# A decoder layer's self-attention: key projection dealt anew, key copies on VectorE, a fifth tile of turned probabilities

**Profiler page.** How to read it: one execution, slowest core, us unless ns; L and a number is a source line. 1 busy time by engine, 2 the same in 40 slices (tenths; PEclk the granted TensorE clock), 3 DMA queues, 4 the chain that set the end, 5 groups by cost and what they waited for, 6 DMA issues and landing times.

```text
span 939.5 us, 15939 instructions
## 1 busy us (share of the span) xinstructions
PE 914.8 (97%) x4668; PEld 750.3 (80%) x4668; DVE 619.0 (66%) x2139; ACT 554.7 (59%) x1676; POOL 524.5 (56%) x503
## 2 busy tenths in 40 slices
PE   9999999998999999999999999999999999999996
PEld 6877777766688878888888888888877888888885
DVE  4655666666447565747656575675888898777656
ACT  4239888888545655655556565475566445555535
POOL 0526666645167465556556546554256498877513
PEclk9999999999999999999999999999999999999999
DMA  7697666653132232422424324142322233321102
GB/s 245 178 245 161 152 149 141 150 129 125 40 102 62 85 118 85 146 85 62 139 80 130 85 77 154 51 146 63 106 103 91 89 135 135 111 103 57 46 0 90
DMA packets 95669, 104.53 MB, mean 111 GB/s; under 512 B 6497, under 2 KB 70113, under 8 KB 94561
## 3 DMA queue, kind: packets, MB, share of 16 engines
q1 hardware_dynamic: 95424, 103.26, 37.8%
q10 hardware_dynamic: 160, 0.26, 0.1%
HBM read 90.92 MB, written 12.58 MB: 110 GB/s over the span
## 4 chain that ended last, share of the span: by engine, by line
PE 73%; DVE 8%; issue 6%; ACT 5%; POOL 4%; DMA 3%; SPq 1%; POOLq 0%; DVEq 0%; ACTq 0%
PE bank L659 14%; PE bank L661 13%; PE bank L660 13%; PE bank L931 5%; PE bank L993 4%; PE bank L990 4%; PE bank L992 4%; PE bank L1151 3%; PE bank L1149 3%; PE bank L1150 3%; ACT prob L1265 3%; PE bank L941 2%; POOL prob L1673 2%; PE bank L814 2%; DVE prob L2063 1%
## 5 line engine op out<-in xcount | busy, mean ns | idle before, releaser
L1673 POOL TENSOR_TENSOR prob<-prob,rinv 128x512 f32<-128x512 f32 x128 | 140.5, 1098 | 251.3 <-DVE rinv L2071 251.2
L1265 ACT ACTIVATE prob<-prob,nmax 128x128 f32<-128x128 f32 x512 | 198.5, 397 | 24.0 <-DVE nmax L2063 24.0
L2063 DVE CUSTOM_DVE_ANT_0 prob<-bank,consts 128x128 f32<-128x128 f32 x512 | 117.7, 286 | 51.0 <-issue 50.9
L659 PE MATMUL bank<-wd_h,aT_h 128*128 128x512 f32 x256 | 101.0, 395 | 3.8 <-DVE aT_l L2229 3.1
L2236 DVE TENSOR_TENSOR xs<-bank,xs 128x512 f32<-128x512 f32 x64 | 44.0, 688 | 85.6 <-PE bank L661 85.6
L1265 ACT ACTIVATION_READ_ACCUMULATOR prob<-prob,nmax 128x1 f32 x512 | 99.9, 195 | 0.0
L660 PE MATMUL bank<-wd_l,aT_h 128*128 128x512 f32 x256 | 99.7, 390 | 0.0
L661 PE MATMUL bank<-wd_h,aT_l 128*128 128x512 f32 x256 | 99.7, 389 | 0.0
L1351 ACT ACTIVATE aT_h<-bank 128x512 fp32r<-128x512 f32 x64 | 38.1, 595 | 85.3 <-PE bank L661 83.5
L2229 DVE TENSOR_TENSOR aT_l<-bank,aT_h 128x512 fp32r<-128x512 f32 x64 | 44.0, 687 | 38.3 <-ACT aT_h L1351 36.0
L931 PE MATMUL bank<-kT,qc 128*128 128x128 f32 x512 | 67.4, 275 | 0.0
(11 more groups left out here) (222 smaller groups left out, 2637.7 us busy)
## 6 DMA issues: line engine op xcount, KB each, us to landing
cw<-fw_dram SPq DMA_DIRECT2D x56, 192.0 KB, 2.8
cm<-fm_dram SPq DMA_DIRECT2D x56, 192.0 KB, 3.1
fw<-fw_dram SPq DMA_DIRECT2D x21, 512.0 KB, 3.9
fm<-fm_dram SPq DMA_DIRECT2D x21, 512.0 KB, 4.8
qS<-q_scratch SPq DMA_DIRECT2D x32, 256.0 KB, 4.7
wd_r<-wd_dram SPq DMA_DIRECT2D x32, 256.0 KB, 4.9
wraw<-wq_dram SPq DMA_DIRECT2D x12, 512.0 KB, 4.6
v_scratch<-v_st SPq DMA_DIRECT2D x16, 256.0 KB, 3.2
```

What stands on the lines that cost most here:

```text
L659: pe.matmul(out, lh, rh, start=first, stop=False)
L1265: a = act.activation(prob[:, i, e, :], prob[:, i, e, :], ACT.Exp, bias=nmax[:, i, e:e + 1], scale=-1.0, accum_out=rsum[:, i, e:e + 1])
L1673: pool.tensor_tensor(prob[:, i], prob[:, i], bcast(rinv[:, i, :], P, True), ALU.mult)\
L2063: m = dve.tensor_tensor_reduce(prob[:, i, e, :], score_bank[:, bass.ts(e, P)], cmask, -scale, 3.4e38, ALU.add, ALU.min, nmax[:, i, e:e + 1])
```

**Old kernel.**

| what | before |
|---|---|
| median of three runs | 940.03 us (939.55 to 940.66) |
| the profiled execution | 941.41 us, its span 939.5 us |
| TensorE matmul busy | 914.8 us, 97% |
| VectorE busy | 619.0 us, 66% |
| ScalarE busy | 554.7 us, 59% |
| GpSimd busy | 524.5 us, 56% |
| TensorE's share of the chain that ended last | 73% |

**Reference program.**

```python
# x, ctx: 8 sequences of 128 tokens, 512 wide, float32
def attn(x, w_qkv, w_o):                     # self-attention: 32 heads of 16, 8 key/value heads
    q, k, v = split(x @ w_qkv)               # 512, 128 and 128 columns
    q, k = rope(q), rope(k)
    p = softmax(mask(q @ k.T * 0.25))        # per head, causal
    return heads(p @ v) @ w_o
def xattn(q, c, Wq, Wk, Wv, Wd):             # cross-attention: 32 query heads, 8 key heads of 128
    Q, K, V = q @ Wq.T, c @ Wk.T, c @ Wv.T
    p = softmax(mask(Q @ K.T * 128 ** -0.5))
    return heads(p @ V) @ Wd.T
x = layernorm(x + attn(x, w_qkv, w_o))
x = layernorm(x + xattn(x, ctx, Wq, Wk, Wv, Wd))
x = layernorm(x + ffn(x))                    # silu-gated, 1792 inner
```

**Modification.** The 60 key parts that lie in the eight iterations follow a table, `KEY_COUNT[b][g]`: 9 in iteration 0, 7 in each of 1 to 5, 13 in iteration 6 and 3 in iteration 7; before, there were 10, then 8 in each of 1 to 6, and 2. Halves 13 and 14 use PSUM banks 0 and 1 instead of 7. VectorE copies the key halves, in the slot behind the one in which a half ended, and ahead of the row maxima where more parts follow. The split key weights have two buffers, and GpSimd splits the last head's too. The turned probabilities rotate through five tiles instead of four. In iterations 0 to 5, from slot 2 on, VectorE takes the reciprocals ahead of the row maxima.

```diff
--- before.py
+++ after.py
@@ -113,6 +113,7 @@
                 qS1 = sb("qS1", [P, 16, P], F32R, r1)
                 v_tok = sb("v_tok", [P, 2, P], F32, r1)
                 v_two = sb("v_two", [P, NG, 2, HD], F32, r1)
+                pT4 = sb("pT4", [P, DM], F32, r1)
             with ExitStack() as r1:
                 with ExitStack() as r6:
                     wq_h = sb("wq_h", [P, NE, KT, P], F32R, r6)
@@ -161,7 +162,10 @@
                 pT = sb("pT", [P, NE, DM], F32, r3)
                 oT_h = sb("oT_h", [P, NE, P], F32R, r3)
                 oT_l = sb("oT_l", [P, NE, P], F32R, r3)
-                wo_r = sb("wo_r", [P, 2, DM], F32, r3)
+                with ExitStack() as r4:
+                    wo_r = sb("wo_r", [P, 2, DM], F32, r4)
+                wk_h1 = sb("wk_h1", [P, KT, P], F32R, r3)
+                wk_l1 = sb("wk_l1", [P, KT, P], F32R, r3)
                 bd1 = sb("bd1", [P, NG, 2, P], F32R, r3)
                 bd0 = sb("bd0", [P, NG, 2, P], F32R, r3)
                 qS0 = sb("qS0", [P, 16, P], F32R, r3)
@@ -174,8 +178,9 @@
                 q_tok = sb("q_tok", [P, DM], F32, r3)
                 k_tok = sb("k_tok", [P, P], F32, r3)
                 wk_r = sb("wk_r", [P, KT, P], F32, r3)
-                wk_h = sb("wk_h", [P, KT, P], F32R, r3)
-                wk_l = sb("wk_l", [P, KT, P], F32R, r3)
+                wk_h0 = sb("wk_h0", [P, KT, P], F32R, r3)
+                wk_l0 = sb("wk_l0", [P, KT, P], F32R, r3)
+                wk_h, wk_l = (wk_h0, wk_h1), (wk_l0, wk_l1)
                 qk_h = sb("qk_h", [P, 5, P], F32R, r3)
                 qk_l = sb("qk_l", [P, 5, P], F32R, r3)
             with ExitStack() as r3:
@@ -416,6 +421,33 @@
         SUMMED, MEASURED = (0, 1, 2, 4, 5), (3, 6, 7)
         MEAN_ORDER = (0, 1, 2, 4, 3, 5)
 
+
+
+        KEY_COUNT = ((2, 1, 1, 0, 1, 3, 0, 1), (1, 2, 0, 0, 1, 2, 0, 1), (1, 1, 0, 0, 1, 1, 0, 3),
+                     (1, 1, 0, 0, 1, 2, 0, 2), (1, 1, 0, 0, 1, 3, 0, 1), (1, 2, 0, 0, 1, 2, 0, 1),
+                     (1, 1, 2, 2, 2, 2, 2, 1), (1, 1, 1, 0, 0, 0, 0, 0))
+
+        def parts_of_slot(b, g):
+
+            first = KT + sum(sum(c) for c in KEY_COUNT[:b]) + sum(KEY_COUNT[b][:g])
+            return [divmod(i, KT) for i in range(first, first + KEY_COUNT[b][g])]
+
+        def half_ended(b, g):
+
+            ended = [n for n, k in parts_of_slot(b, g) if k == KT - 1]
+            return ended[0] if ended else None
+
+
+        def key_weights(w, g):
+            return w[(g - 1) % 2 if g else 0][:, :, :]
+
+
+        def key_bank(n):
+            return {13: 0, 14: 1}.get(n, 7)
+
+        def prob_tile(s):
+            return pT4[:, :] if s % 5 == 4 else pT[:, s % 5, :]
+
         def value_bank(t):
 
             return t if t < 8 else t - 6 if t < 14 else t - 10
@@ -695,18 +727,19 @@
                         mm.then_inc(v_ready, 1)
             pe.wait_ge(ctx_h_ready, 2 * KT)
             pe.wait_ge(ctx_l_ready, 2 * KT)
-            def key_part(g, h, k):
-
+            def key_part(n, k):
+
+                g, h = n // 2, n % 2
                 if k == 0:
                     pe.wait_ge(wk_h_ready, g + 1)
                     pe.wait_ge(wk_l_ready, g + 1)
-                    if h == 1:
-                        pe.wait_ge(k_copied, 2 * g + 1)
-                    elif g == 0:
+                    if n == 0:
                         pe.wait_ge(v_copied, 14)
+                    elif n in (13, 14):
+                        pe.wait_ge(qk_l_ready, 2 * NB - 14 + n)
                     else:
-                        pe.wait_ge(k_copied, 2 * g)
-                mm = split_product(bank[7][:, :], wk_h[:, k, :], wk_l[:, k, :],
+                        pe.wait_ge(k_copied, 13 if n == 15 else n)
+                mm = split_product(bank[key_bank(n)][:, :], key_weights(wk_h, g)[:, k, :], key_weights(wk_l, g)[:, k, :],
                                    cT_h[h][:, k, :], cT_l[h][:, k, :], k == 0, k == KT - 1)
                 if k == KT - 1:
                     mm.then_inc(k_done, 1)
@@ -733,7 +766,10 @@
 
                 if b == 0:
                     pe.wait_ge(k_done, 2 * NG - 1)
+                    pe.wait_ge(k_copied, 2 * NG - 2)
                     pe.wait_ge(qk_l_ready, 2 * NB)
+                if b == 1:
+                    pe.wait_ge(k_copied, 2 * NG - 1)
                 if b >= 2:
                     pe.wait_ge(xnT_l_ready, b - 1)
                 turn_rows(b, XN_BANK[b], b + 1, xnT_turned)
@@ -826,7 +862,7 @@
                 v = v_two[:, :, :, :].rearrange("p g a d -> p (g a d)")
                 for j in range(4):
                     at = 2 * HD * (4 * q + j) - HD * q
-                    mm = pe.matmul(bank[6][32 * j:32 * j + 32, :], v[:, at:at + 2 * HD], pT[:, j, :],
+                    mm = pe.matmul(bank[6][32 * j:32 * j + 32, :], v[:, at:at + 2 * HD], prob_tile(8 * b + 4 * q + j),
                                    start=(q == 0), stop=(q == 1), skip_group_check=True)
                 mm.then_inc(pv_ready, 1)
 
@@ -838,9 +874,6 @@
                                        e == 0, e == NE - 1)
                 if hi == NE:
                     mm.then_inc(oT_used, 1)
-
-            KEY_PARTS = {4: ((0, 0),), 5: ((0, 1), (0, 2), (0, 3)), 7: ((1, 0), (1, 1))}
-            LAST_KEY_PARTS = {3: ((0, 0),), 5: ((0, 1), (0, 2)), 6: ((0, 3),), 7: ((1, 0), (1, 1))}
 
             def self_iteration(b):
                 first, last = b == 0, b == NB - 1
@@ -862,11 +895,8 @@
                         self_out(b - 1, 2, NE)
                     if g == 4:
                         self_values(b, 0)
-                    if first:
-                        for k in {0: (0, 1), 1: (2,), 2: (3,)}.get(g, ()):
-                            key_part(0, 1, k)
-                    elif g < 2:
-                        key_part(b, 1, 2 + g)
+                    for n, k in parts_of_slot(b, g) if g < 4 else ():
+                        key_part(n, k)
                     if b + 2 < NB:
                         if g == 2:
                             project_q(b + 2, 0, 1)
@@ -875,9 +905,8 @@
                         if g == 6:
                             project_kv(b + 2)
                             turn_queries(b + 2)
-                    if not last:
-                        for h, k in (KEY_PARTS if b + 2 < NB else LAST_KEY_PARTS).get(g, ()):
-                            key_part(b + 1, h, k)
+                    for n, k in parts_of_slot(b, g) if g >= 4 else ():
+                        key_part(n, k)
                     if last:
                         for i in {0: (0,), 1: (1, 2), 2: (3,)}.get(g, ()):
                             early_rows(i)
@@ -907,7 +936,7 @@
             turn_queries(1)
             value_tile(15)
             for k in range(KT):
-                key_part(0, 0, k)
+                key_part(0, k)
             for b in range(NB):
                 self_iteration(b)
             early_q_tile(2, 2, KT)
@@ -1198,10 +1227,6 @@
                 act.wait_ge(ctx_in[k], 16 * (h + 1))
                 act.activation(cT_h[h][:, k, :], cT_r[:, k, :], ACT.Copy).then_inc(ctx_h_ready, 1)
 
-            def key_out(g, h):
-                act.wait_ge(k_done, 2 * g + h + 1)
-                act.activation(kT[:, g, bass.ts(h, 512)], bank[7][:, :], ACT.Copy).then_inc(k_copied, 1)
-
             def v_round(g, h):
                 act.wait_ge(v_in[h], 16 * (g + 1))
                 if counted(8 * (g - 1) + 4 * h + 4):
@@ -1272,9 +1297,9 @@
                 if s == 0:
                     for i in range(4):
                         act.wait_ge(v_out[i], 64)
-                if counted(2 * b + g // 4):
-                    act.wait_ge(pv_ready, 2 * b + g // 4)
-                act.activation(pT[:, g % 4, :], bank[4 + g % 2][:, :], ACT.Copy).then_inc(pT_copied, 1)
+                if s >= 5:
+                    act.wait_ge(pv_ready, (s - 5) // 4 + 1)
+                act.activation(prob_tile(s), bank[4 + g % 2][:, :], ACT.Copy).then_inc(pT_copied, 1)
 
             def heads_round(b):
                 act.wait_ge(pv_ready, 2 * b + 2)
@@ -1298,12 +1323,8 @@
                     if last and g == 7:
                         q_out(0, 1, True, 1)
                     self_turned(b, g)
-                    if g == (3 if first else 2):
-                        key_out(b, 1)
                     if first and g in (4, 5):
                         wo_round(g - 2)
-                    if g == 6 and not last:
-                        key_out(b + 1, 0)
                     if last:
                         for i in {0: (0,), 1: (1, 2), 2: (3,)}.get(g, ()):
                             xn_round(i)
@@ -1322,7 +1343,6 @@
             qk_round(0, 1)
             exps(0, 0)
             qk_round(1, 0)
-            key_out(0, 0)
             for b in range(NB):
                 self_iteration(b)
             q_out(0, 2, True)
@@ -1682,9 +1702,13 @@
 
             def wk_round(g):
                 pool.wait_ge(wk_in, 16 * (g + 1))
-                if g > 0:
```

(36 more changed lines are left out.)

**After the run.** Change in run time: +0.4%.

| | before | after |
|---|---|---|
| median of six runs | 940.38 us (939.55 to 941.45) | 943.84 us (943.58 to 944.88) |
| ratio, 95% interval | | 1.004 (1.003 to 1.005) |
| the profiled execution | 941.41 us, span 939.5 us | 944.88 us, span 943.0 us |
| start of the last value product of the self-attention | 241.28 us | 245.79 us |

A forecast was written before the change was run, and what follows sets the result against it. TensorE was taken to bound the kernel where the change acts; 4.1 us from six moved parts and 1.5 us from waits in iterations 0 to 5 made about 5.5 us, so 934.5 us, range 931.5 to 938.0.

The forecast's parts named there:

- Reciprocals ahead of the maxima start GpSimd earlier: Iterations 0 to 5: early reciprocals start GpSimd earlier, helping gain 1.5 us of the 3 us of waits there.
- Six parts leave iterations where TensorE has no room: Self-attention: six key parts of 0.69 us leave iterations where TensorE has no room, 4.1 us gained.
- Iteration 6 takes five parts more and stays unchanged within 1 us: Iteration 6: five more parts, 3.5 us, fill about that much TensorE waiting, so its length stays within 1 us.
- The fifth tile and the copies off ScalarE feed the waits that remain: Iterations 0 to 5: ScalarE, freed of 12.2 us waiting and key copies, helps gain 1.5 us of 3 us of waits.
- The stages behind pass it on: Stages after the self-attention: bound by TensorE, they should pass on the gain of about 5.5 us.
- The way to the other side: Key copies and early reciprocals delay maxima about 0.7 us in two slots per iteration; iteration 6 grows 3.5; 943 us; slower 0.06.

The follow-up runs named there:

- the old deal and the late weights: Changed kernel with reciprocals behind the maxima and key parts dealt as before, last head's weights split by GpSimd only in slots 2 and 3: 941.40 us.

**Why the prediction was wrong.**

A gain of about 5.5 us was forecast, and the kernel became 3.5 us slower (943.84 for 940.38 us). The main cause is the reciprocals ahead of the row maxima: alone in the kernel before they take it from 940.8 to 945.7 us, and on top of the key copies and the fifth tile from 939.3 to 943.6 us. The new deal of the key parts costs 3.0 to 3.2 us on the same base (939.3 to 942.5 us); by the timelines somewhat under half of it lies in iterations 6 and 7, to which the parts go, and the rest in iterations 0 to 5, which they leave. The copies and the fifth tile by themselves make the kernel 1.3 us faster. In brackets, the difference from the kernel before in the same rounds (940.4 to 940.8 us):

| | reciprocals behind | reciprocals ahead |
|---|---|---|
| parts dealt as before | 939.31 us (-1.3) | 943.63 us (+3.1) |
| parts dealt anew | 942.52 us (+1.7) | 943.84 us (+3.5), the change |

The two costs do not add up. Where this can be followed, one delay covers the other: slot 7 of iteration 2, with three parts for two in the new deal, and slot 0 of iteration 3 take 5.21 us together with neither, 5.42 with the new deal, 5.82 with the early reciprocals and 5.82 with both. It was followed in this pair of slots only.

**Reciprocals ahead of the maxima start GpSimd earlier, as part of 1.5 us gained: wrong, they cost 4.3 us on that base.** GpSimd gains when the exponentials are ready as VectorE comes by; when they are not, VectorE waits with the next maxima behind it, and ScalarE needs those for its next exponentials. The changed kernel in iteration 3 (start us, us, instruction):

```profile
138.91 0.40 ACT L1290 ACTIVATE prob<-prob,nmax 128x128 f32<-128x128 f32 x1 [0.28 <-DVE nmax L2087]
...
139.91 0.40 PE L838 MATMUL bank<-bd,qS 128*128 128x256 f32 x2
...
140.09 0.39 ACT L1290 ACTIVATE prob<-prob,nmax 128x128 f32<-128x128 f32 x1
...
140.60 0.18 DVE L2095 RECIPROCAL rinv<-rsum 128x4 f32<-128x4 f32 x1 [1.72 <-ACT prob L1290]
...
140.75 0.29 DVE L2087 CUSTOM_DVE_ANT_0 prob<-bank,consts 128x128 f32<-128x128 f32 x1
...
141.72 0.40 ACT L1290 ACTIVATE prob<-prob,nmax 128x128 f32<-128x128 f32 x1 [0.33 <-DVE nmax L2087]
...
144.52 0.40 ACT L1290 ACTIVATE prob<-prob,nmax 128x128 f32<-128x128 f32 x1 [0.39 <-DVE nmax L2087]
```

The exponentials of successive units start 2.81 and 2.80 us apart: 1.69 us to the reciprocal, 0.15 to the maxima, 0.97 to the next exponentials. The maxima start 0.84 us behind the matmuls of their scores (139.91 to 140.75), against 0.52 us in the run with the reciprocals behind (171.92 to 172.44). Six slots of this are 16.8 us; TensorE's slots 2 to 7 of iteration 4 before took 16.02 us (157.70 to 173.72). Slots 2 to 7 hardly lengthen, since the units are made ahead; the lag is paid in slot 0 that follows, 3.44 us instead of 2.81 with the old deal and early reciprocals. In the lines above VectorE begins the maxima only behind the reciprocal that stands ahead of them in the program and that had waited 1.72 us. The Trainium skill says of this order "ACT/DVE/GPSIMD are strict FIFO" ("Perfetto Trace Analysis", Tensor Engine Instruction), and these lines agree.

**Six parts leave iterations where TensorE has no room, 4.1 us gained: wrong, it gained nothing.** The step read TensorE's busy 21.77 of 22.00 us as its bound in each slot. In the changed kernel with the reciprocals behind the maxima, iteration 4, dealt as before but for the one missing part, takes 21.74 us, against 21.72 with that part. With 12 key parts (8.3 us of matmuls) left out of slots 5 and 7 of the kernel before, it took 941.85 against 941.24 us. Those slots kept their lengths (2.89 and 2.40 us), and TensorE's wait for the normalised probabilities behind them grew by the part that was gone: behind slot 7 from 0.18 to 0.87 us, behind slot 5 from none to 0.67. The chain scores, maxima, reciprocal, normalise, turn sets their lengths (traced in slot 7), and the parts had been fitted to it. In slot 2 leaving out the same amount six times gave 2.6 us. No wait showed behind slot 2 or slot 5 before; leaving work out is what told them apart. The Trainium skill warns that matmul busy time is a poor measure of the distance to the peak, since matmuls are pipelined ("Perfetto Trace Analysis", Identifying the Most-Contended Engine). No run here measures that distance; what they show is that busy time did not tell the bound either: with the parts left out the window of one iteration has 20.43 us busy instead of 21.78, and the iteration is as long.

**Iteration 6 takes five parts more and stays unchanged within 1 us: wrong, it grew from 21.14 to 22.81 us.** Five parts, 3.5 us, were set against "about that much waiting". TensorE's waits for normalised probabilities there, up to the first turn of iteration 7, were 3.0 us before and 0.8 after, so only about 2.2 us of room was used. Of the growth, slot 0 went from 2.82 to 3.99 us: a key half had ended in the slot before, its copy stands behind the maxima there, and TensorE waited 0.89 us for bank 7; some of the lag of the early reciprocals is paid there too. With the reciprocals put behind the maxima again, slot 0 still took 3.36 us with a wait of 0.60 us for the copy. In that run two parts in slot 1 of iterations 1 and 5 cost 0.46 us each (3.47 for 3.01 us), as that slot was full. Iteration 7 grew by 0.7 us with one part more; its last turn comes behind a wait of 0.62 us for normalised probabilities that was not there before, and what makes those late was not traced.

**The fifth tile and the copies off ScalarE feed the waits that remain: right in kind, small in size.** ScalarE's 12.2 us of waiting for value products is gone, but with both in place and nothing else new, iterations 1 to 5 fell by only 0.1 us each, to 21.74. So ScalarE's waits had cost next to nothing there; iteration 0 gave 1.4 us.

**The stages behind pass it on: nearly.** At the last value product the changed kernel was 4.5 us late, at the end 3.5. The 1 us came back within the cross-attention, where ScalarE's copies `qc` start 4.4 us late (331.8 to 336.2 us) and the last of them 3.4 us late (649.2 to 652.6); which wait took it up was not traced.

**The way to the other side was named, at about 943 us, with a chance of 0.06.** Its one half, early reciprocals that hold back the maxima, is what the runs show. Its other half, key copies that hold them back too, comes true in few places: with the old deal the copies stand behind the maxima nearly everywhere, and that kernel with the reciprocals behind took 939.3 us, so there they are no brake; in the new deal a copy stands ahead of the maxima in slot 0 of iteration 2 and in slot 1 of iteration 3. The changed kernel with the reciprocals behind, there:

```profile
108.54 0.66 PE L850 MATMUL bank<-consts,prob 128*128 128x128 f32 x4 [0.87 <-POOL prob L1693]
...
109.15 0.67 DVE L2149 COPY kT<-bank 128x512 f32<-128x512 f32 x1
...
109.76 0.28 DVE L2087 CUSTOM_DVE_ANT_0 prob<-bank,consts 128x128 f32<-128x128 f32 x1
...
111.94 0.55 PE L850 MATMUL bank<-consts,prob 128*128 128x128 f32 x3 [0.52 <-POOL prob L1693]
```

The maxima start 1.22 us behind the turn, against 0.63 with the old deal (105.52 to 106.15), and the slot takes 3.40 us instead of 2.82; slot 1 gives 0.2 us of it back. By these timelines this copy is about 0.4 us of what the new deal costs; no run moved it alone. With all copies on ScalarE the changed kernel took 949.8 us, mostly by new waits for them. Nor did iteration 6 grow by the whole 3.5 us of its parts, so that 943 us came near partly by luck. The chance was far too low. The timeline of the kernel before had the warning: in slot 5 of iteration 4 the reciprocal, even behind the maxima, still came too early for ScalarE.

```profile
167.15 0.18 DVE L2071 RECIPROCAL rinv<-rsum 128x4 f32<-128x4 f32 x1 [0.19 <-ACT prob L1265]
```

**What to carry to other kernels.**

An engine that is busy 99% of a stage can still not be what sets the length of its slots: work may have been fitted into slots whose length a chain on other engines sets, and a small wait that recurs at one place in every iteration (0.18 us behind slot 7 here, for the normalised probabilities) is a mark of it. A slot without one may be bound in the same way (slot 5 here) or not (slot 2): ask of each slot whether its work could leave without a wait growing, and leave it out to see. Before an operation is put first on an in-order engine, compare when its input is ready with when the operation behind it could start, and follow who needs that one: here the reordering closed a ring (exponentials, reciprocal, next maxima, next exponentials) of 2.8 us a slot through two engines that were only 72% and 83% busy (15.79 and 18.26 of 22 us). When a changed kernel is partly undone, look for waits that the undoing brings: one of 2.93 us made the deal look harmless.

**What the runs showed of the hardware.**

TensorE's granted clock fell behind long waits inside an otherwise dense stage. With the old deal and the late weights it stood still for 2.93 us, up to 206.04 us, and the clock was 1.00 until 207, then 0.73 and 0.64 in the windows to 212 us, between its two levels of 1.2 and 2.4 GHz; the value product there took 1.93 us instead of 1.07. With the key copies on ScalarE it waited 2.13 us for a copy, up to 67.69 us, and this window followed, at the lower level, 1.2 GHz:

```profile
68.00:70.00 2.00, 2.00 (x6) 1.60 (x5) 0.00 (x0) 1.08 (x6) 0.43 (x1) 0.50 0.98 339
```

Behind two waits of 1.79 us in the same execution, up to 115.92 and 208.16 us, it was 0.50 too. Waits of 0.9 us, as in the changed kernel, left the clock at 1.00 in its windows. Such a wait can cost more than its own length: slot 0 of iteration 0 took 5.71 us instead of 2.77, 2.94 us more for a wait of 2.13 and the slow matmuls behind it. It need not: iteration 6 with the wait of 2.93 us took 23.77 us and 21.41 without it, 2.36 us more, as 1.8 us of other waits went.
